# Projection weights and value tiles regrouped at the start of a transformer layer on eight cores

### Which function is being tuned?

```python
q, k, v = x @ wq.T, x @ wk.T, x @ wv.T                 # x: 4 x 512 x 1024, float32
q, k = rope(q), rope(k)
scores = q @ k.T / sqrt(32)                            # per head, causal
chunk_max = masked.reshape(..., 32, 16).max(-1)
_, topk_idx = top_k(chunk_max, 8)
allowed = causal & (chunk_mask | k_pos < 128 | k_pos > q_pos - 128)
attn = softmax(where(allowed, scores, NEG)) @ v
x = layernorm(x + attn @ wo.T)
x = layernorm(x + (silu(x @ gate) * (x @ up)) @ down)  # gate, up, down = (int - zero) * scale, groups of 128
```

### What does the change do?

The first group of weights now holds query tiles 0 and 1, key tile 0 and all values (640 columns a block instead of 384), the second key tile 1 and query tiles 2 and 3 (384 instead of 512), the last query tiles 4 to 7 (512 instead of 640). While blocks land, key tile 0, query tiles 0 and 1 and value tiles 0 and 1 are projected; value tiles 2 and 3 follow, with the picks inside value tile 3; key tile 1 and query tile 2 stand between the scores; the first rotation projects query tiles 3 and 4 alone. Every weight block has its own home, so none of the late ones waits for an earlier one of its group. The first turned tile has a stage of its own, and query tile 1 is sent right behind it. The order of work on ScalarE and VectorE is moved to match, and three idle matmuls are left out.

```diff
 WO_RING = 4
-W_LATE_RING = 6
-Q_FROM = (0, 1, 3, KV_HEADS)
-W_GROUPS = (("w_first", KV + P), ("w_second", KV + 2 * P), ("w_late", HID - Q_FROM[2] * P))
-W_AT = (0, KV + P, 2 * KV + 3 * P)
+Q_FROM = (0, 2, 4, KV_HEADS)
+W_GROUPS = (("w_first", KV + 3 * P), ("w_second", 3 * P), ("w_late", HID - Q_FROM[2] * P))
+W_AT = (0, KV + 3 * P, KV + 6 * P)
+W_IN_PLACE = 6
 W_LOADS = len(W_GROUPS) * KT
...
 ROPE_AT = {tile: r for r, tile in enumerate(ROPES)}
-FIRST_BANK = {("v", 3): 5, ("k", 0): 6, ("k", 1): 7, ("v", 0): 3, ("v", 1): 4, ("v", 2): 6, ("q", 0): 5, ("q", 1): 2, ("q", 4): 6}
-FIRST_ORDER = (("k", 0), ("q", 0))
-THEN_ORDER = (("k", 1), ("q", 1))
-BESIDE_SCORES, FILLS_BEHIND = (("v", 0), ("v", 1), ("q", 2)), (0, 12, 12, 12, 12, 24)
+FIRST_BANK = {("k", 0): 6, ("q", 0): 5, ("q", 1): 7, ("v", 0): 3, ("v", 1): 4, ("v", 2): 2, ("v", 3): 5, ("k", 1): 6, ("q", 4): 6}
+FIRST_ORDER = (("k", 0), ("q", 0), ("q", 1), ("v", 0), ("v", 1))
+THEN_ORDER = (("v", 2), ("v", 3))
+BESIDE_SCORES, FILLS_BEHIND = (("k", 1), ("q", 2)), (0, 9, 9, 9, 9, 12)
 BY_PE = 1
 STACKS = {"k": (0, 0, 1), "q": (0, 1, 0)}
-PICK_AT = {2: "k", 3: "q"}
+PICK_AT = {3: "k", 5: "q"}
 Q_BANK = 5
 AHEAD = 4
...
     return sum(n != BY_PE for n in range(r % 2, r + 1, 2))
+
+
+def sent_out(r):
+
+    return sent(r) - (r % 2 == 0 and r > 0)
...
             if group == 1:
-                in_slot = 3 * HID // width
-                return view(slot_space, kt * 2 * width, width, F32) if kt < in_slot else y[:, 0, (kt - in_slot) * width:(kt - in_slot + 1) * width]
-            s = kt % W_LATE_RING if group else kt
-            return w_in[:, s * width:(s + 1) * width]
+                return view(slot_space, kt * 2 * width, width, F32)
+            if group == 0 and kt >= W_IN_PLACE:
+                return y[:, kt - W_IN_PLACE, 0:width]
+            return w_in[:, kt * width:(kt + 1) * width]
...
             if kind == "v":
-                return slice(W_AT[1], W_AT[1] + KV)
-            at = W_AT[0] + P + n * P if kind == "k" else W_AT[1] + KV + (n - 1) * P if n else W_AT[0]
+                return slice(W_AT[0] + 3 * P, W_AT[0] + 3 * P + KV)
+            if kind == "k":
+                at = W_AT[1] if n else W_AT[0] + 2 * P
+            else:
+                at = W_AT[0] + n * P if n < Q_FROM[1] else W_AT[1] + P + (n - Q_FROM[1]) * P
             return slice(at, at + P)
...
-                    sp.wait_ge(w_lo, n - W_LATE_RING + 1 if n >= 2 * KT + W_LATE_RING else KT)
+                    sp.wait_ge(w_lo, KT)
                 (name, _), kt = W_GROUPS[n // KT], n % KT
-                sp.dma_start(w_part(n), d[name][kt * P:(kt + 1) * P, :]).then_inc(w_loaded[w_slot(n)], 16)
+                sp.dma_start(w_part(n), d[name][kt * P:(kt + 1) * P, :]).then_inc(w_loaded[n], 16)
...
             sp.dma_start(ks[96:128, :, :], d["indicator"]).then_inc(const_in, 16)
             sp.dma_start(ident32[:, :], d["ident32"]).then_inc(const_in, 16)
-            for n in range(2 * KT + 2, 2 * KT + 4):
+            for n in range(2 * KT, W_LOADS):
                 load_w(n)
             send_out(0)
-            for n in range(2 * KT + 4, W_LOADS - 2):
-                load_w(n)
+            send_out(2)
             send_in(0)
             for s in range(2):
                 sp.dma_start(edge_diag[s][:, :, :, :].rearrange("p j n w -> p (j n w)"), d["edge0"]).then_inc(edge_in, 16)
-            send_out(2)
-            load_w(W_LOADS - 2)
             send_in(2)
-            load_w(W_LOADS - 1)
             send_out(3)
             send_in(3)
...
                 act.wait_ge(*((rotated, r) if r else (first_rotated, 1)))
-                if r >= 2:
-                    wait(act, rope_out[r % 2], 16 * sent(r - 2))
-                if r in (2, 3):
-                    act.wait_ge(picked, 1 if r == 2 else 3)
-                copy(stage[:, r % 2, 0, 0:width], r_out[:, 0:width] if r else r_cos[0][:, :]).then_inc(rot_hi if r else first_hi, 1)
+                if r > 3:
+                    act.wait_ge(rope_out[r % 2], 16 * sent_out(r - 2))
+                if r == 3:
+                    act.wait_ge(picked, 3)
+                copy(staged(r)[:, 0, 0:width], r_out[:, 0:width] if r else r_cos[0][:, :]).then_inc(rot_hi if r else first_hi, 1)
...
-            for n in range(KT, KT + 4):
+            high_w(KT)
+            take_v(0)
+            take_v(1)
+            for n in range(KT + 1, KT + 4):
                 high_w(n)
             rotated_hi(0)
-            for n in range(KT + 4, KT + 6):
-                high_w(n)
             rotated_hi(1)
-            for n in range(KT + 6, 2 * KT):
-                high_w(n)
+            high_w(KT + 4)
+            take_v(2)
             act.wait_ge(picked, 1)
             copy(ks[0:96, 0, :], bank[FIRST_BANK["k", 0]][0:96, :]).then_inc(placed, 1)
             for n in range(2):
                 act.wait_ge(picked, n + 2)
                 copy(qs[0:96, 2 * n:2 * n + 2, :], halves[n][0:96, :, :]).then_inc(placed, 1)
+            take_v(3)
+            for n in range(KT + 5, 2 * KT):
+                high_w(n)
+            rotated_hi(2)
             for n in range(2 * KT, 2 * KT + 4):
                 high_w(n)
-            rotated_hi(2)
-            take_v(0)
             rotated_hi(3)
-            take_v(1)
...
                 for k, f in enumerate(projection(tile)):
-                    picks = PICK_AT.get(k // len(PARTS)) if tile == ("q", 1) and k % len(PARTS) == 0 else None
+                    if tile == ("v", 3) and k == 0:
+                        pe.wait_ge(rope_read, ROPE_AT["q", 0] + 1)
+                    picks = PICK_AT.get(k // len(PARTS)) if tile == ("v", 3) and k % len(PARTS) == 0 else None
                     if picks == "k":
...
                 last.then_inc(v_ready if tile[0] == "v" else rope_ready, 1)
             def begin_query_tile(n):
...
+                pe.wait_ge(rope_read, ROPE_AT[before] + 1)
             def scores(g, u):
                 tile, heads = S_UNITS[u]
...
                     for r in (ROPE_AT["q", g], ROPE_AT["k", g // PER_KV]):
-                        pe.wait_ge(rope_sent[r % 2], 16 * 3 * sent(r))
+                        pe.wait_ge(rope_sent[r % 2] if r else first_sent, 16 * 3 * sent_out(r))
...
                 for tile, k, f in rest[sum(FILLS_BEHIND[:u]):sum(FILLS_BEHIND[:u + 1])]:
+                    if k == 0 and tile == ("k", 1):
+                        pe.wait_ge(placed, 1)
                     if k == 0 and tile == ("q", 2):
-                        pe.wait_ge(rope_read, ROPE_AT["q", 0] + 1)
+                        pe.wait_ge(v_read, BLOCKS)
+                    if tile == ("k", 1) and k % len(PARTS) == 0:
+                        pe.wait_ge(w_lo, KT + k // len(PARTS) + 1)
                     last = f()
                     if k == KT * len(PARTS) - 1:
...
                 if g == 0:
-                    pe.wait_ge(v_read, 2)
                     idle(IDLE_BIAS, ST_BANKS[0], c16)
...
                     values(g - 1)
                 tiles = projected_beside(g)
-                if g == 0:
-                    tiles = [("v", 2), ("v", BLOCKS - 1)] + tiles
                 beside = [f for tile in tiles for f in projection(tile)]
                 if g >= OUT_FROM:
...
                         if tile and tile[0] == "q" and k % (KT * len(PARTS)) == 0:
                             begin_query_tile(tile[1])
-                        if tile == ("q", AHEAD - 1) and k % (KT * len(PARTS)) == 0:
-                            pe.wait_ge(v_read, BLOCKS)
-                        if tile == ("v", 3) and k % (KT * len(PARTS)) == 0:
-                            pe.wait_ge(rope_read, ROPE_AT["q", 2] + 1)
-                        if tile == ("q", AHEAD - 1) and k % len(PARTS) == 0:
+                        if tile == ("q", AHEAD) and k % len(PARTS) == 0:
                             pe.wait_ge(w_lo, 2 * KT + row + 1)
...
-            low_w(KT)
             dve.wait_ge(rot_in, 16)
             rope(0)
             rope(1)
             sum_first_tile()
-            low_w(KT + 1)
+            low_w(KT)
             low_first_tile()
-            for n in range(KT + 2, 2 * KT):
+            rope(2)
+            for n in range(KT + 1, KT + 5):
                 low_w(n)
-            rope(2)
             dve.wait_ge(const_in, 48)
             dve.wait_ge(pool_set, 4)
             for u in range(2):
                 reduce(0, u)
+            for n in range(KT + 5, 2 * KT):
+                low_w(n)
             bias_first(0)
-            rope(3)
-            low_w(2 * KT)
             for u in range(2, 4):
                 reduce(0, u)
+            low_w(2 * KT)
+            reduce(0, 4)
             low_w(2 * KT + 1)
-            reduce(0, 4)
-            low_w(2 * KT + 2)
+            rope(3)
             reduce(0, 5)
             choose(0)
+            low_w(2 * KT + 2)
             rope(4)
```

(69 more changed lines are left out.)

### What does the profiler show before the change?

The page is one execution under the profiler, slowest core; times in us unless marked ns, Lnnn a source line. Parts: engine busy times, 40 slices in busy tenths (PEclk is TensorE's granted clock), DMA queues, the critical chain, the costliest instruction groups (busy, mean ns, idle before and its releaser), DMA issues.

```text
span 326.0 us, 7202 instructions; the slowest of 8 cores (315.1 to 326.0 us)
## 1 busy us (share of the span) xinstructions
PE 297.7 (91%) x2739; PEld 228.7 (70%) x2739; DVE 253.6 (78%) x533; ACT 227.0 (70%) x505; POOL 157.5 (48%) x164
## 2 busy tenths in 40 slices
PE   6789979989989989998999989998999979999990
PEld 2335857857766655445978878887888858888880
DVE  1769986588999869767777877888688848888885
ACT  3747353356589965316798979997789848888892
POOL 4012740363566738018319575657484644556313
PEclk9799989999999999999999999999999979999996
DMA  6999655025737657899999999999999999300003
GB/s 173 311 323 294 177 127 116 19 58 172 233 108 190 73 144 121 146 175 199 197 193 164 208 183 179 214 174 186 182 200 196 178 206 218 114 0 0 3 2 129
DMA packets 18642, 51.20 MB, mean 157 GB/s; under 512 B 2264, under 2 KB 9336, under 8 KB 16760
## 3 DMA queue, kind: packets, MB, share of 16 engines
q0 software_dynamic: 2016, 22.02, 39.5%
q1 hardware_dynamic: 16160, 27.41, 30.3%
q10 hardware_dynamic: 432, 1.31, 1.3%
HBM read 69.98 MB, written 2.78 MB: 223 GB/s over the span
## 4 chain that ended last, share of the span: by engine, by line
DMA 51%; PE 31%; SPq 5%; POOL 5%; DVE 3%; issue 2%; ACT 1%; POOLq 0%; DVEq 0%; ACTq 0%
DMA x_space<-w 25%; PE bank L1258 12%; DMA w_in<-z_rows 11%; PE bank L1273 8%; PE bank L973 5%; DMA w_in<-woT 4%; DMA slot_space<-w_second 3%; DMA q_stack<-q_turned 2%; DMA k_turned<-rope_stage 2%; DMA q_turned<-rope_stage 2%; DMA sz_gu<-slot_space 2%; PE bank L1056 2%; SPq L537 1%; PE bank L1103 1%; POOL x_space L673 1%
## 5 line engine op out<-in xcount | busy, mean ns | idle before, releaser
L1545 DVE TENSOR_TENSOR bank<-bank,scales_in_sbuf 128x512 f32<-128x512 f32 x173 | 120.1, 698 | 32.6 <-PE bank L1258 26.3
L934 ACT ACTIVATE bank<-bank,scales_in_sbuf 128x256 f32<-128x256 f32 x318 | 129.2, 444 | 22.9 <-PE bank L1258 10.1
L1258 PE MATMUL bank<-q_stack,w_space 128*128 128x256 f16 x384 | 54.6, 276 | 1.2 <-DMA w_space<-w 1.1
L973 PE MATMUL bank<-x_space,w_space 128*128 128x256 f16 (+1 forms) x240 | 38.5, 301 | 5.1 <-DVE w_space L1326 4.5
L1258 PEld LDWEIGHTS bank<-q_stack,w_space 128*128 128x128 f16 x384 | 37.5, 99 | 6.8 <-issue 1.3
L768 POOL CAST rope_stage<-k_stack 128x256 f16<-128x256 f32 x28 | 11.1, 395 | 61.8 <-PE bank L1273 46.1
L1258 PE MATMUL bank<-q_stack,x_space 128*128 128x256 f16 x256 | 37.1, 275 | 2.9 <-DMA x_space<-w 2.9
L880 ACT ACTIVATE x_space<-bank 128x512 f32<-128x512 f32 (+2 forms) x48 | 24.7, 526 | 20.1 <-PE bank L1087 10.9
L973 PEld LDWEIGHTS bank<-x_space,w_space 128*128 128x128 f16 x240 | 22.5, 99 | 19.9 <-DVE x_space L1332 6.1
L1258 PEld LDWEIGHTS bank<-q_stack,x_space 128*128 128x128 f16 x256 | 24.9, 98 | 6.7 <-issue 3.4
L673 POOL TENSOR_TENSOR w_space<-w_space,w_in 128x1024 f16<-128x1024 f16 x12 | 25.4, 2117 | 1.0 <-DMA w_in<-z_rows 1.0
(11 more groups left out here) (139 smaller groups left out, 554.9 us busy)
## 6 DMA issues: line engine op xcount, KB each, us to landing
w_space<-w POOLq DMA_DIRECT2D x6, 1536.0 KB, 34.7
w_in<-z_rows SPq DMA_DIRECT2D x14, 512.0 KB, 35.6
x_space<-w POOLq DMA_DIRECT2D x4, 1536.0 KB, 50.9
w_in<-woT SPq DMA_DIRECT2D x8, 512.0 KB, 6.6
slot_space<-w POOLq DMA_DIRECT2D x2, 1536.0 KB, 24.9
turn_space<-w POOLq DMA_DIRECT2D x2, 1536.0 KB, 30.6
w_in<-w_late SPq DMA_DIRECT2D x8, 320.0 KB, 8.8
x_space<-xT SPq DMA_DIRECT2D x8, 256.0 KB, 7.4
```

The lines of the kernel that those rows point to most:

```text
L934: last = nc.scalar.activation(part, part, ACT.Copy, scale=by[:, half:half + 1])
L973: return nc.tensor.matmul(out, lhs(a, kt), rhs(c, kt), start=(begins and kt == 0 and n == 0), stop=(kt == KT - 1 and n == len(PARTS) - 1), ...
L1258: last = nc.tensor.matmul(halves[chain(i)][:, half, :], weights(i)[:, half * HID + g * P:half * HID + (g + 1) * P], x1s[a][:, g, :], start ...
L1545: nc.vector.tensor_tensor(halves[b], halves[b], over_tokens(by), ALU.mult).then_inc(dve_took, 1)
```

### How long did it take before?

| | before |
|---|---|
| device time, median of 3 runs | 324.84 us (323.48 to 327.11) |
| profiled execution: span of the slowest core, its own time on the device | 326.0 us |
| spans of the eight cores | 315.1 to 326.0 us |
| mean granted tensor clock, by core | 0.972 to 0.992 |
| TensorE (PE) busy | 297.7 us (91%) |
| VectorE (DVE) busy | 253.6 us (78%) |
| ScalarE (ACT) busy | 227.0 us (70%) |
| GpSimd (POOL) busy | 157.5 us (48%) |
| HBM read | 69.98 MB |

### Faster or slower?

Run time went down by 0.72%.

| | before | changed |
|---|---|---|
| device time, median of 20 runs each | 326.52 us | 324.04 us |
| ratio of the changed kernel to the one before | | 0.9928, 95% interval 0.9902 to 0.9953 |
| span of the profiled execution, slowest core | 326.0 us | 321.0 us |
| TensorE / VectorE / GpSimd busy | 297.7 / 253.6 / 157.5 us | 294.8 / 255.7 / 158.4 us |

The change is worth 0.7%, about 2.4 us. The 321 us of the forecast was a gain of 3.8 us from the 324.84 us of the first three runs, or of 5.5 us from the 326.52 us that twenty runs give. A later comparison, with six executions of the changed kernel, gave 1.0004 (0.9939 to 1.0069), which overlaps the first interval between 0.9939 and 0.9953: the gain is small and not beyond doubt on every chip. Executions in which cores of a die ran at a lower clock are left out of all ratios.

The account below looks back on a forecast made before the run. To the first rotation's end, tensor engine and VectorE alternate as the limit, transfers holding up both. About 8 us gained, less 2.5 (later bias) and 1.5 (query tile 2's sends), leaves 4 us, carried through: 321 us, between 317 and 326.

Parts of the forecast that it names:

- The load stage gets longer, the first scores come 1 to 1.5 us later: Load stage: first loads grow about 3 us, products per block 1 to 2 us; first scores 1 to 1.5 us later.
- Key tile 1 among the scores makes the bias about 2.5 us later: First scores: the key tile projected among them spaces them wider, so the bias comes about 2.5 us later.
- Two value tiles leave the first rotation, 5.2 us: First rotation: two value tiles leave it, three of its stretches of 16 matmuls, a gain of 5.2 us.
- The 1.82 us wait for q_stack and most of the 1.6 us at the low clock go, 3.4 us together: First rotation: early sends of query tile 1 remove the 1.82 us wait and most of 1.6 us at low clock.
- Query tile 2's sends set the new end and take back about 1.5 us: End of first rotation: the second query tile's sends should set it, taking back about 1.5 us.
- 4 us at the end of the rotation: End of first rotation: net gain of 4 us, an end near 57.5 us instead of 61.3.
- Everything behind follows in relative order: Behind the first rotation: everything keeps its relative order, so the 4 us gain carries through undiminished.
- The other side, a gap ahead of the bias with slow matmuls behind it: First stage tensor-bound below full clock, late key tile, growing bias gap: about 329 us; slower by over 1%, chance 0.13.

### Why was the forecast right in direction and too large?

Times below are read at the turn of the bias, the eight small matmuls by which the tensor engine transposes the mask of chosen chunks of one head. The first rotation is the stretch from the first such turn to the second. q_stack holds the turned query tiles that the scores read, and is filled by DMA.

The main cause of the measured outcome: two value tiles, 48 matmuls, were moved out of the first rotation into the stage in which the weights land. The rotation (from the first turn of the bias to the second) went from 18.5 to 14.3 us in the mean of the eight cores; with 48 matmuls put back into it, it was 17.3 us long, so 3.0 of the 4.2 us came back, and the attention was done 4.3 us later than in the changed kernel. That kernel took 1.0045 of the time before (1.0002 to 1.0088), on a chip where the changed kernel itself was not run. The main cost is key tile 1, which went into the place ahead of the first bias and of query tile 2. With it behind query tile 2 the kernel took 0.9890 (0.9795 to 0.9985) and 0.9899 (0.9828 to 0.9969) of the time before on two chips, and the attention was done 1.8 and 2.5 us earlier than in the first trace of the changed kernel.

Point by point:

- *The load stage gets longer, the first scores come 1 to 1.5 us later.* Right in kind, smaller: 0.8 us. The tensor engine took the doubled products nearly without falling behind, 7.92 of 8 us busy from 12 to 20 us.
- *Key tile 1 among the scores makes the bias about 2.5 us later.* Right; 3.0 us in the median, with 2.58 us of it an open wait of the tensor engine on all eight cores.
- *Two value tiles leave the first rotation, 5.2 us.* Right as work: 48 matmuls are 5.2 us at 0.11 us each. Put back, they made the rotation 3.0 us longer, as they fill waits first.
- *The 1.82 us wait for q_stack and most of the 1.6 us at the low clock go, 3.4 us together.* This is the step that failed, a term of the sum that was mis-sized: it was worth 0.6 us. From the first turn of the bias to the second stretch of projection matmuls, which holds the wait and the slow matmuls, the eight cores went from 6.5 to 5.1 us in the mean, and 0.9 of these 1.4 us are the eight matmuls that left the first stretch, counted among the 5.2 already. Two things were wrong. The numbers were read from the slowest core, where the place took 8.0 us: over the eight cores of the kernel before the wait was 0 to 2.66 us, 1.40 in the mean, and only three cores ran the stretch behind it slowly (3.49, 2.89 and 2.38 us against 1.91). And nothing was put down for what would stand there in its place. The wait did go, but the new 2.58 us gap ahead of the bias brings the low clock to six of eight cores, whose first stretch is 1.27 to 1.91 us instead of 1.04, and the two at full clock wait 1.1 us for VectorE's maxima instead. With ten more idle matmuls in the gap all eight cores had the full clock there and waited for the maxima, and still took 4.8 us: most of what was lost again is VectorE's, and 0.3 us is the clock's. The granted clock in these places is 0.50 or 1.00. The Trainium skill, TensorE: Matmul & The Clock Gate, Part 1, says that the gate knows two states, half and full rate, and falls back after idle time; the 0.50 and 1.00 here agree.
- *Query tile 2's sends set the new end and take back about 1.5 us.* Right: 0.8 to 2.0 us of wait on all eight cores, 1.45 in the mean.
- *4 us at the end of the rotation.* It was 1.1 us in the median of the cores and 1.4 in the mean. With the failed term at 0.6 us the forecast's own sum comes to that: 5.2 and 0.6 gained, less 2.8 (the bias, in the mean) and less 1.45. On the slowest core the end came 3.1 us earlier (61.28 to 58.15 us), and the forecast had been read from that core.
- *Everything behind follows in relative order.* Nearly: a further 1.2 us came in the second rotation. Before, seven cores waited 0.5 to 2.1 us for query tile 3 near 69 to 73 us, of which the forecast knew the 0.50 of one core; in the changed kernel three wait, 0.3 to 1.1 us. From the third bias turn to the end of the attention nothing more moved (-2.3, then -2.4 us).
- *The other side, a gap ahead of the bias with slow matmuls behind it.* The gap and the slow matmuls came as described; they took part of the gain and not all of it.

Open: how much the early send of query tile 1 is worth (with it put back, the kernel took 1.0044 of the time before on one chip, 0.9996 to 1.0093, and 0.9947 on another, 0.9908 to 0.9987), and why the gain was 0.7% in the first comparison and not seen in a later, coarser one (1.0004, 0.9939 to 1.0069).

### What carries over to other kernels?

A wait or a slow stretch on the slowest core is one draw; before a sum counts on removing it, look at the same place on every core, count its mean, and ask which wait comes next when this one is gone. Work moved into the stage that waits for loads was nearly free here (0.8 us), but what is moved into the gap that it leaves stands ahead of someone: order tiles on every engine and queue by who reads them first. Filling a gap with idle matmuls pays only where the clock is what holds the stretch behind it; here it was worth 0.3 us there and nothing in the kernel's time.

### What did the runs show of the hardware?

- A write of 128 KB from on-chip memory to device memory (query tile 2's) took 2.1 to 2.3 us on 16 cores of the changed kernel and 2.9 to 4.4 us on 16 of a kernel that differs by ten idle matmuls some 7 us earlier. It took 2.1 to 3.7 us on the eight cores of the kernel before. The Trainium skill, DMA: Bandwidth & Descriptors, Anatomy of one DMA, fits about 2.0 us fixed plus the bytes at 436 GB/s, for the GpSimd path; an estimate by it is 2.3 us for this write. The changed kernel's traces agree, the 4.4 us does not, and there the measurement decides.
- The low tensor clock moves with the gap. Behind the 2.58 us gap six of eight cores of the changed kernel had a mean granted clock of 0.88 to 0.89 from 45 to 60 us, and two had 1.00. Bridging 2.2 us of the gap gave 1.00 on seven of eight cores, and on the eighth a wait of 4.40 us behind it gave 0.50 from 60 to 66 us.
- The same kernel, the one before, took 322.7, 322.8 and 327.8 us on three chips. The ratio of another kernel to it, with query tile 1 sent late, was 1.0044 (0.9996 to 1.0093) on one of them and 0.9947 (0.9908 to 0.9987) on another, so small gains are to be compared on one chip.
